# Hybrid layer: the gate projected in the first half of slot B0, copied out between the gelus, one silu over all of it

## What was changed

The four matmuls of the gate move from units 3 to 6 of slot B0 to units 0 to 3. ScalarE copies each piece out of the bank to its place in `zs`, one after each pair of gelus, and after the last pair applies one silu in place to the whole of `zs`, 2048 columns, where four silus of 512 columns stood. The weighing of expert 0 and the turning of the normed tile take the places in slot B0 that they have in the other slots.

```diff
-            def z_silu(b, q, k):
+            def keep_z(b, q, k):
+
                 dh, th = k // TH, k % TH
                 act.wait_ge(prep_full, PREP_USES * (b - 1) + P_Z + k + 1)
                 nc.scalar.activation(zs[q][:, dh, th * BANK:(th + 1) * BANK], prep_bank[:, :],
-                                     ACT.Silu).then_inc(prep_free, 1)
+                                     ACT.Copy).then_inc(prep_free, 1)
+
+            def z_silu(b, q):
+
+                act.wait_ge(prep_free, 1 + PREP_USES * b)
+                nc.scalar.activation(zs[q][:, :, :], zs[q][:, :, :], ACT.Silu).then_inc(z_ready, 1)
...
                 h, m, p = has(i, 1), has(i, 2), has(i, -1)
+                if slot == "B0" and i > 0 and has(i, 0):
+                    keep_z(i, q, pair)
                 if slot == "B0" and i > 0 and has(i, 0) and pair < DH:
                     prep_end(i, q, pair)
...
-                    silus = (0, 1, 2, 3) if slot == "B0" and has(i, 0) and i > 0 else ()
-                    early = 2
-                    if silus:
+                    if slot == "B0" and has(i, 0) and i > 0:
                         silu_set()
-                        for k in silus[:early]:
-                            z_silu(i, q, k)
-                        if mslot == "A2" and m:
-                            norm_turned(i, LN_FFN2, 0)
-                    if silus and experts:
-                        weigh_expert(i, f, g, 0)
-                    for k in silus[early:]:
-                        z_silu(i, q, k)
-                    if silus and mslot == "A2" and m:
-                        norm_turned(i, LN_FFN2, 1)
+                        z_silu(i, q)
                     if exps:
                         exp_ln_set()
...
-                    if not silus and experts:
+                    if experts:
                         weigh_expert(i, f, g, 0)
...
-                            if not silus and mslot == "A2" and m:
+                            if mslot == "A2" and m:
                                 norm_turned(i, LN_FFN2, 0)
...
-                if has(i, 0) and i > 0 and slot == "B0" and 3 <= unit < 7:
-                    prep_z(i, unit - 3)
+                if has(i, 0) and i > 0 and slot == "B0" and unit < 4:
+                    prep_z(i, unit)
```

More of the change, by code:

```diff
@@ L194, in hybrid_kernel @@
         conv_ready = sem("conv_ready")
+        z_ready = sem("z_ready")
         bc_hi = sem("bc_hi")
```

## The program it belongs to

```python
xz = jnp.einsum('bsd,ed->bse', xn, in_w)
xi, z = jnp.split(xz, 2, axis=-1)           # 256 channels each
xs = jax.nn.silu(causal_conv(xi) + conv_b)
...
h = dA_t * h + dBx_t                        # scan over time, 16 states per channel
y = y + xs * D
y = y * jax.nn.silu(z)                      # the gate
out = jnp.einsum('bse,de->bsd', y, out_w) + residual
...
h = gelu(jnp.einsum('td,edf->etf', tokens, w1))   # 8 experts, top 2 weighed
out_all = jnp.einsum('etf,efd->etd', h, w2)
```

## The kernel as it stood

| what | value |
|---|---|
| median of 3 runs | 1844.62 us (1841.24 to 1844.79) |
| the profiled execution: own time / span | 1843.87 us / 1842.0 us |
| TensorE matmul busy | 1500.5 us (81%) |
| VectorE busy | 1525.9 us (83%) |
| ScalarE busy | 1282.6 us (70%) |
| GpSimd busy | 350.5 us (19%) |
| chain of work that ended last | PE 43%, DVE 37%, issue 10%, DMA 5%, ACT 4% |

### Its profile

The page is one execution under the profiler, slowest core; times in us unless marked ns, Lnnn a source line. Parts: engine busy times, 40 slices in busy tenths (PEclk is TensorE's granted clock), DMA queues, the critical chain, the costliest instruction groups (busy, mean ns, idle before and its releaser), DMA issues.

```text
span 1842.0 us, 21268 instructions
## 1 busy us (share of the span) xinstructions
PE 1500.5 (81%) x7346; PEld 968.7 (53%) x7346; DVE 1525.9 (83%) x2216; ACT 1282.6 (70%) x2327; POOL 350.5 (19%) x420
## 2 busy tenths in 40 slices
PE   6363356966688999789988998799988887999998
PEld 3120023533355666456655565566655665777776
DVE  3999999899999989998999989998999999413220
ACT  3454445863678778777977787777877785676865
POOL 0001101220122212222222222212222222211222
PEclk9675578977798999899998999899999998999999
DMA  3257645984488668976798669876797787543444
GB/s 94 57 114 145 140 103 109 190 170 91 96 161 159 119 129 171 175 135 126 151 181 155 129 121 184 161 133 126 149 190 139 140 160 136 106 79 59 69 81 80
DMA packets 86698, 240.06 MB, mean 130 GB/s; under 512 B 7565, under 2 KB 34240, under 8 KB 67520
## 3 DMA queue, kind: packets, MB, share of 16 engines
q0 software_dynamic: 58320, 223.37, 63.8%
q1 hardware_dynamic: 28272, 15.34, 2.9%
HBM read 11.14 MB, written 4.19 MB: 8 GB/s over the span
## 4 chain that ended last, share of the span: by engine, by line
PE 43%; DVE 37%; issue 10%; DMA 5%; ACT 4%; POOL 0%; POOLq 0%; DVEq 0%; ACTq 0%
DVE hs L926 13%; PE ffn_bank L1347 12%; PE ffn_bank L1359 10%; DVE hs L938 7%; DVE hs L916 7%; PE prep_bank L1269 5%; PE bc_bank L1359 4%; DMA ypost<-hs 4%; PE bc_bank L1307 3%; PE bc_bank L1347 2%; DVE fn L968 1%; ACT wout_tmp L616 1%; PE side_bank L1334 1%; PE prep_bank L1277 1%; DVE du L904 1%
## 5 line engine op out<-in xcount | busy, mean ns | idle before, releaser
L926 DVE TENSOR_TENSOR_SCAN hs<-dA,hs 128x1024 f32<-128x1024 f32 x256 | 571.7, 2274 | 0.2
L1347 PE MATMUL ffn_bank<-fnT,w1s 128*128 128x512 f32 x928 | 481.2, 638 | 67.6 <-ACT hid L624 52.1
L1359 PEld LDWEIGHTS ffn_bank<-w2s,hid 128*128 128x128 f32 x3328 | 411.9, 195 | 32.9 <-issue 22.6
L1359 PE MATMUL ffn_bank<-w2s,hid 128*128 128x128 f32 x3328 | 412.4, 278 | 0.0
L1307 PE MATMUL bc_bank<-bcs,sel 96*128 96x512 bf16 x512 | 215.4, 428 | 219.2 <-DVE hs L916 183.4
L624 ACT ACTIVATE hid<-ffn_bank 128x512 f32<-128x512 f32 x464 | 267.4, 599 | 101.7 <-PE ffn_bank L1347 98.9
L1347 PEld LDWEIGHTS ffn_bank<-fnT,w1s 128*128 128x128 f32 x928 | 182.2, 203 | 265.9 <-issue 150.1
L938 DVE TENSOR_TENSOR hs<-hs,bc_bank 128x1024 f32<-128x1024 f32 x256 | 301.3, 1213 | 23.6 <-PE bc_bank L1307 22.8
L451 POOL DMA_DIRECT2D ypost<-hs x128 | 109.5, 855 | 1108.2 <-DVE hs L938 1091.3
L616 ACT ACTIVATE wout_tmp<-ffn_bank,wt 128x128 f32<-128x128 f32 x832 | 236.2, 379 | 119.0 <-PE ffn_bank L1359 118.8
L462 POOL DMA_DIRECT2D xres<-wout_tmp x256 | 240.9, 1062 | 371.4 <-ACT wout_tmp L616 331.9
(11 more groups left out here) (187 smaller groups left out, 1377.8 us busy)
## 6 DMA issues: line engine op xcount, KB each, us to landing
ypost<-hs POOLq DMA_DIRECT2D x128, 1024.0 KB, 7.1
xres<-wout_tmp POOLq DMA_DIRECT2D x256, 256.0 KB, 7.7
delta<-aux POOLq DMA_DIRECT2D x14, 1024.0 KB, 13.3
delta<-soft POOLq DMA_DIRECT2D x7, 1024.0 KB, 13.3
piX<-in_x SPq DMA_DIRECT2D x8, 512.0 KB, 4.3
xres<-in_x SPq DMA_DIRECT2D x8, 512.0 KB, 10.7
out<-xres SPq DMA_DIRECT2D x8, 512.0 KB, 7.3
w1s<-in_w SPq DMA_DIRECT2D x1, 1024.0 KB, 6.4
```

What stands on the lines that cost most here:

```text
L926: last = nc.vector.tensor_tensor_scan(h[:, dh, :], dA[j % 3][:, dh, :], h[:, dh, :], 0.0, ALU.mult, ALU.add)
L1347: nc.tensor.matmul(ffn_bank[bank][:, :], w1s[:, e, fc * P:(fc + 1) * P], fnT[f][:, th * BANK:(th + 1) * BANK], start=True, stop=True).then ...
L1359: last = nc.tensor.matmul(ffn_bank[bank][:, tb * C:(tb + 1) * C], hid[:, v, fc, tb * P:(tb + 1) * P], w2s[:, e, fc, :], start=(fc == 0), s ...
```

## Expected

The prediction took VectorE to set the pace into B0 and TensorE through B1 and B2. Steps 3 to 6 gaining about 2.2 us each, the others nothing, gave minus 9 us: 1836 us, range 1825 to 1850.

## Measured

New time over old: 1.0044, so close to no change.

| | before | changed |
|---|---|---|
| median | 1844.51 us (7 runs, 1841.24 to 1845.85) | 1852.67 us (7 runs, 1847.88 to 1856.94) |
| ratio | | 1.0044, 95% interval 1.003 to 1.0059 |
| span of the profiled execution | 1842.0 us | 1850.8 us |
| TensorE / VectorE / ScalarE busy | 1500.5 / 1525.9 / 1282.6 us | 1502.9 / 1526.9 / 1296.3 us |
| mean granted TensorE clock | 0.900 | 0.900 |

The account below looks back on a forecast made before the run.

Parts of the forecast that it names:

- ScalarE would no longer wait for the gate: Slot B0: ScalarE's 4.06 us wait before the last silu goes; first gelu of B1 comes near 1220.5, 2.2 us earlier.
- the last gelu of B0: Slot B0, gates in units 0 to 3: this gelu was to end near 1205, before table loads, silu, weighing and decays.
- The added work: ScalarE: four copies of about 0.60 us and one silu of about 2.0 us replace four silus of 0.60: plus 2.0 us.
- TensorE sets the pace through B1 and B2: Slots B1 and B2: TensorE was taken as the bound there, held up by the first gelu of B1 at 1222.66.
- The 6.7 us a step in which VectorE waits for spreads: B1 and B2: VectorE's waits in three places, from which the rest of its B0 delay was to be regained.
- VectorE would be late in B0 by 2.7 us: Slot B0: three gate matmuls of 1.02 us ahead of a spread delay VectorE's second multiplication by C by up to 2.7 us.
- The way to the other side that the forecast named: VectorE never regains 1.5 to 2.7 us of B0's late spread in four to five steps: about 1853 us; slower, chance 0.20.
- Step 7, for which no gain was forecast: Step 7: taken as paced by the residual, so its term was nothing.
- A steady step: One step of the kernel before, taken as about 198 us, with VectorE busy 185 us of it.
- the sum: Whole kernel: steps 3 to 6 gain about 2.2 us each, steps 1, 2 and 7 nothing: minus 9 us, 0.5%.

## Looking back

### Why the prediction was wrong

The kernel became 0.44% slower (ratio 1.0044, 1.003 to 1.0059), where 0.5% faster had been forecast. The forecast gain did not come because TensorE's head start ends at a bank that VectorE holds. The main cause of the loss is TensorE's clock: in each of steps 3 to 6 the change makes TensorE early in slot B1, the second of a step, it stands idle there for 3.35 us, and the next stretch, for which VectorE then waits, runs at 1.2 GHz; in slot A1, later in the same step, half of the attention's projection runs at 1.2 GHz too. With the idle stretches before these two places filled by useless matmuls the changed kernel took 1842.39 us (ratio 0.9989, 0.9978 to 1.0), so the clock there accounts for the whole loss.

- That ScalarE would no longer wait for the gate, and would start the gelus of the next slot earlier, was right. It was forecast as 2.2 us and is 5.2 us beside the place of the slot in time: the last gelu of B0, which the forecast had ending near 1205, ended at 1212.94, or 1202.7 with the 10.2 us taken off by which this kernel comes to the slot later, and the work between it and the first gelu of B1 took 14.7 us and not 15.5. The added work was sized right: one silu of 2048 columns takes 1.91 us, a copy 0.60.
- That TensorE sets the pace through B1 and B2, so that an earlier gelu is an earlier end, is the step that failed. A head start gets as far as the middle of B1 (unit 4 of 8) and no further. There TensorE has to spread a row of C over the partitions, into a bank that VectorE lets go only after a scan of 4.47 us. In the kernel before, TensorE came to that spread just as the bank came free: it stood 5.72 us after the start of the scan, and with TensorE early it stands 5.65 us after it. So 0.07 us was there to gain, and the earlier gelus became 3.35 us of waiting at that spread. With the two slow places at full clock, slot B1 takes as long as before within 0.2 us, and the kernel too within 0.2%. The trace of before had it: the spread stood at 1228.84, right after VectorE's first multiplication behind that scan (from 1227.51, 1.2 us) had let the bank go.
- The 6.7 us a step in which VectorE waits for spreads, in three places, were read as TensorE's lateness that a head start would take away. The first of them, 1.79 us in the multiplication by C at the end of B1, comes from TensorE's work after that spread: two products, a convolution, two products and a convolution. It starts when VectorE lets the bank go, and a head start before it doesn't move it. With the idle stretches filled 1.72 us of it are still there, and the other two, 2.16 and 2.71 us, are the same before the change, with it, and with the stretches filled.
- That VectorE would be late in B0 by 2.7 us, because the gates stand ahead of a spread, was too much for three steps of the four: in steps 3, 5 and 6 it waits 0.55 us there and is then ahead at the residual, where its wait of 1.2 us is gone; in step 4 it waits 2.1 us, near to what was feared. The way to the other side that the forecast named (1853 us, VectorE never gets back that delay) has the measured time, but not its cause: in steps 3, 5 and 6 slot B0 became 0.7 us shorter, and only in steps 2 and 4 1.0 us longer. Step 7, for which no gain was forecast, is 4.4 us shorter, 2.7 with the idle stretches filled; why stays open. A steady step takes 201.3 us in the trace of before, not 198; no term of the sum hangs on that.
- The clock was in no term of the sum. Over the kernel its mean is 0.900 with and without the change, so the mean does not show the loss; the place of the slow stretches moved. Before, in steps 3 to 6, one lay in B3, as at 1280.9 to 1284.3 (0.50 granted), and B1 had none; with the change B1 has one in each of those steps and B3 none, and the 16 matmuls of the product in B1 take 3.15 to 3.49 us in place of 1.95. In A1 the slow stretch that began some 7 us behind the second half of the attention's projection before (1345.7 to 1349.1) lies on it now, and that half takes 3.47 to 3.65 us in place of 2.02. Together these make the two slots 12.0 us longer in four steps, 1.3 to 1.8 us each time.

The link from idle time to clock was tested from both sides. With four matmuls put into the idle stretch in B1 alone the kernel took 1844.65 us (ratio 1.0002); with ScalarE made 2.0 us later there, so that the stretch shrank to 2.5 us, 1846.68 us (1.0013), faster than the changed kernel with more work. In both the product took 1.95 us again in all four steps. With the stretch in A1 alone filled the projection was fast, but the kernel took 1850.28 us (1.0034), which can't be told from the changed kernel; in the one execution that was traced the loss in B1 had grown. So B1 is shown to carry most of the loss, and what A1 adds is small: 1844.65 us with B1 alone filled against 1842.39 with both, with intervals that overlap (0.999 to 1.0014, 0.9978 to 1.0).

Left open is why the projection in A1 is slow in the changed kernel: the idle time before it is 2.44 us with and without the change, and the clock fell in one and not in the other. The Trainium skill, "TensorE: Matmul & The Clock Gate", Part 1, says that the window of the monitor that sets this clock is free-running and does not reset when a kernel starts, and that the number of slow matmuls at the start of one kernel differs from run to run. The uneven times in A1 when B1 alone was filled (2.02, 2.93, 3.33 and 3.65 us in steps 3 to 6, at the same idle time) would fit that; no run here shows the monitor itself.

### What to carry to other kernels

Before an engine is given a head start, find the next thing that it waits for from the engine that runs beside it, here a bank that a scan holds: the head start ended there and turned into 3.35 us of idle time on TensorE. When busy times and mean clock hardly change and the time does, set the two traces beside each other instruction by instruction, and compare the durations of equal matmuls behind idle stretches. A few matmuls into a bank that is about to be overwritten are a cheap test of whether the clock is the cause.

### What the runs showed of the hardware that was not expected

- Idle stretches of 3.35 us on TensorE before the spread were followed by 1.2 GHz in B1 of all four steps, in the changed kernel and in the one with A1 alone filled; with 2.5 us there (ScalarE made later) the clock stayed up in all four. At 2.44 us, in A1, both were seen. So these rows give no one length of idle time at which the clock falls. The Trainium skill, "TensorE: Matmul & The Clock Gate", Part 1, gives 1.2 GHz as the level after idleness and 2.4 GHz after activity; the trace agrees, with 0.55 granted behind the idle 3.35 us.
- The slow stretch in B3 (before) and those in B1 and A1 (changed) come at the same place, within 0.7 us, in each of steps 3 to 6. So a head start that ended in the same 3.35 us of idle time in each step put slow stretches onto the path four times over, and 0.55% hung on that here (1.0044 against 0.9989).
